# Attention in quads of heads: weighted sums issued two batches at a time, contexts turned in the exponentials' banks, scaled by GpSimd

## The edit

The weighted sums of a quad with a successor are issued two batches at a time, after every second batch of pieces; the ring `c_pt` grows from 8 to 16 tiles. The last quad keeps single sums. The turned context goes into a bank of the pieces' ring, no longer of the units'. ScalarE copies it to SBUF (`c_raw`), VectorE takes the reciprocals of the sums from there, five unit steps later, and GpSimd multiplies into `ctx`. The order of the piece banks is now worked out ahead (`line_up`): each piece or turn takes the bank that was used longest ago, and the last quad has six of them. The last half of all is turned and scaled by VectorE alone, as before.

```diff
         HALF0 = batches.index((0, 3))
+        RAW1 = 4
+        BEHIND = 5
...
-        RING = len(units(range(QH))) + 3
-        assert RING % SLOTS == 0
+        RING = len(units(range(QH))) + 1
...
                     done += on_scalar(m)
...
                 if m == 0 and behind:
+                    yield "last pv", NBATCH - 2
                     yield "last pv", NBATCH - 1
                 if m == 2 and behind:
                     yield "last turn", 1
-                if m:
+                if m and not ahead:
+                    yield "pv", m - 1
+                elif m and m % 2 == 0:
+                    yield "pv", m - 2
                     yield "pv", m - 1
                 if m == HALF0 + 3:
                     yield "turn", 0
...
+        def follows(n):
+            return n < QUADS - 1, n < QUADS - 2, n > 0
+        def slot_of(n, k):
...
+        TAIL = (QUADS - 1, 1)
+        line = {}
+        line_bank = []
+        line_before = []
+        def line_up():
+            used = {bank: None for bank in PIECE_BANKS}
+            for n in range(QUADS):
+                if n == QUADS - 1:
+                    used.update({(before_step(n) + u) % SLOTS: "unit" for u in range(SLOTS)})
+                for what, a in schedule(*follows(n)):
+                    key = {"piece": ("piece", n, a), "turn": ("turn", n, a), "last turn": ("turn", n - 1, a)}.get(what)
+                    if key is None:
+                        continue
+                    bank = min(used, key=lambda b: used[b] if isinstance(used[b], int) else -1)
+                    line[key] = len(line_bank)
+                    line_before.append(used[bank])
+                    used[bank] = len(line_bank)
+                    line_bank.append(bank)
+        line_up()
+        def pieces_done(n, p):
+            return line["piece", n, p] + 1
...
-            pt = sb("c_pt", [P, 2 * QH, 512], stack=sc_)
+            pt = sb("c_pt", [P, PT_RING, 512], stack=sc_)
...
+            raw = sb("c_raw", [P, 2, TILES // 2, QH, HD + 1], stack=sc_)
             c_ld = [sem(f"c_ld{u}") for u in range(4)]
...
                                 d += 1
+                            if m == RAW1 and n:
+                                scale(n - 1, 1)
+                        scale(n, 0)
                         assert d == DIAG
+                    def scale(n, half):
+                        pool.wait_ge(c_rec, n * 2 + half + 1)
+                        from_ = raw[:, half, :, :, :]
+                        to = ctx[:, n // 2, half * 4:half * 4 + 4, n % 2 * QH * HD:(n % 2 + 1) * QH * HD]\
+                            .rearrange("p t (h d) -> p t h d", d=HD)
+                        nc.gpsimd.tensor_tensor(to, from_[:, :, :, 0:HD],
+                                                rec[:, half, :].rearrange("p (t h o) -> p t h o", h=QH, o=1)
+                                                .broadcast_to([P, TILES // 2, QH, HD]), ALU.mult).then_inc(c_ctx, 1)
                     for n in range(0, QUADS):
                         mask(n, 0)
...
+                    def context(n, half):
+                        k = line["turn", n, half]
+                        act.wait_ge(c_sb, k + 1)
+                        if n:
+                            act.wait_ge(c_ctx, n * 2 + half - 1)
+                        c4 = psum[:, line_bank[k], :].rearrange("p (t h w) -> p t h w", h=QH, w=VW)
+                        nc.scalar.activation(raw[:, half, :, :, :], c4[:, :, :, 0:HD + 1],
+                                             ACT.Copy).then_inc(c_ex, 1)
+                    def exponentials(n, p):
+                        m, h = divmod(p, QH)
+                        k = line["piece", n, p]
+                        w = span(*batches[m])[1]
...
+                                             scale=SCALE3).then_inc(c_ex, 1)
+                        if h == QH - 1:
...
+                    def tail_context():
+                        n, half = TAIL
+                        dve.wait_ge(c_tt, 1)
+                        c4 = psum[:, PIECE_BANKS[0], :].rearrange("p (t h w) -> p t h w", h=QH, w=VW)
+                        r4 = rec[:, 2, :].rearrange("p (t h o) -> p t h o", h=QH, o=1)
                         ch.link(nc.vector.reciprocal(r4, c4[:, :, :, HD:HD + 1]))
-                        o = ctx[:, bass.ds(pair, 1), half * 4:half * 4 + 4, i * QH * HD:(i + 1) * QH * HD]\
...
+                    def invert(n, half):
+                        wait_apart(dve, c_ex, line["turn", n, half] + 1, passed_v)
+                        nc.vector.reciprocal(rec[:, half, :].rearrange("p (t h o) -> p t h o", h=QH, o=1),
+                                             raw[:, half, :, :, HD:HD + 1]).then_inc(c_rec, 1)
...
-                                context(pair_last, (u - 1) % 2, a, slot, used)
+                            elif what == "join":
+                                join(n, (n + 1) % 2, used)
+                                continue
                             else:
-                                if what == "join":
-                                    join(n, (u + 1) % 2, used)
+                                if what == "turn":
+                                    due.append((k + BEHIND, n, a))
+                                elif what == "last turn":
+                                    due.append((k + BEHIND, n - 1, a))
                                 continue
                             k += 1
...
+                                invert(*due.pop(0)[1:])
+                        for _, m, a in due:
+                            invert(m, a)
                     for k, unit in list(enumerate(FIRST_UNITS))[HALF_UNITS:]:
...
+                    def turned(n, half, bank):
                         pe.wait_ge(c_oe, n * 2 + (half + 1))
                         for t in range(4):
                             at_ = (half * 4 + t) * P
-                            last = nc.tensor.transpose(psum[:, slot, t * P:(t + 1) * P], ot[:, at_:at_ + P], ident[:, :])
-                        last.then_inc(c_ap, 1)
-                    def piece(n, p, u, behind):
+                            last = nc.tensor.transpose(psum[:, bank, t * P:(t + 1) * P], ot[:, at_:at_ + P], ident[:, :])
+                        return last
+                    def wait_bank(k):
+                        before = line_before[k]
+                        if before == "unit":
+                            pe.wait_ge(c_ac, before_step(QUADS - 1))
+                        elif before is not None:
+                            pe.wait_ge(c_ex, before + 1)
+                        return line_bank[k]
+                    def turn(n, half):
+                        turned(n, half, wait_bank(line["turn", n, half])).then_inc(c_sb, 1)
+                    def piece(n, p, u):
                         m, h = divmod(p, QH)
                         half, j = batches[m]
                         q0, w = span(half, j)
-                        banks = piece_banks(n)
-                        if p >= len(banks):
-                            pe.wait_ge(c_ex, n * PIECES + p - len(banks) + 1)
-                        elif p >= len(PIECE_BANKS):
...
-                        pe.wait_ge(c_ex, n * PIECES + (m + 1) * QH)
+                        pe.wait_ge(c_ex, pieces_done(n, (m + 1) * QH - 1))
                         if m in diags:
                             pe.wait_ge(c_af, n * DIAG + (diags.index(m) + 1) * QH)
...
```

More of the change, by code:

```diff
@@ L1272, in schedule @@
                 for h in range(QH):
-                    if h == 4:
-                        if m == 0 and behind:
-                            yield "last pv", NBATCH - 1
-                        if m:
-                            yield "pv", m - 1
                     yield "piece", m * QH + h
@@ L1294, in layers, with before_step @@
         PIECE_BANKS = (3, 4, 5)
[L1295 to L1311, removed]
+        PT_RING = 4 * QH
+        def follows(n):
+            return n < QUADS - 1, n < QUADS - 2, n > 0
+        def slot_of(n, k):
+            return (before_step(n) + k) % SLOTS
+        def before_step(n):
+            shorter = len(units(range(1))) if n == QUADS - 1 else 0
+            return n * RING + FIRST - shorter
+        TAIL = (QUADS - 1, 1)
[19 more added lines that the diff above has]
+            return line["piece", n, p] + 1
         with ExitStack() as sc_:
@@ L1324, in layers @@
             ot = sb("c_ot", [P, S], stack=sc_)
-            rec = sb("c_rec", [P, 2, TILES // 2 * QH], stack=sc_)
+            rec = sb("c_rec", [P, 3, TILES // 2 * QH], stack=sc_)
+            raw = sb("c_raw", [P, 2, TILES // 2, QH, HD + 1], stack=sc_)
             c_ld = [sem(f"c_ld{u}") for u in range(4)]
@@ L1337, in layers @@
             c_oe = sem("c_oe")
+            c_ctx = sem("c_ctx")
+            c_tt = sem("c_tt")
+            c_rec = sem("c_rec")
             LOADS = STACKS + 1
@@ L1401, in mask @@
                                 p = m * QH + h
```

(107 more changed lines are left out.)

1 line of the change is left out of this document (removed).

## The computation

```python
qkv = hidden_states @ qkv_w + qkv_b
q, k, v = jnp.split(qkv, 3, axis=-1)          # each (b, s, 32, 16)
q = _rope(q, cos, sin)
k = _rope(k, cos, sin)
scores = jnp.einsum('bqhd,bkhd->bhqk', q, k) * scale
scores = scores + (1.0 - causal) * MASK_VAL
probs = jax.nn.softmax(scores, axis=-1)
ctx = jnp.einsum('bhqk,bkhd->bqhd', probs, v).reshape(b, s, e)
return ctx @ out_w + out_b
```

## Where the time went without the edit

| | before |
|---|---|
| time, median of 3 runs (lowest to highest) | 703.06 us (702.08 to 704.8) |
| the profiled execution, its own time | 702.38 us |
| its span on the slowest core, number 4 | 700.7 us |
| spans of the 8 cores | 689.9 to 700.7 us |
| busy: TensorE / VectorE / ScalarE / GpSimd | 591.6 / 494.9 / 277.6 / 239.8 us |
| 400 to 420 us: TensorE / VectorE / ScalarE / GpSimd | 19.13 / 17.01 / 13.85 / 6.82 us |
| 480 to 500 us, the same | 18.99 / 16.90 / 13.55 / 6.25 us |
| 560 to 580 us, the same | 19.09 / 16.96 / 13.15 / 6.68 us |
| 600 to 620 us, the same | 17.67 / 8.57 / 15.67 / 6.90 us |

### Profiler output for the unedited kernel

The page is one execution under the profiler, slowest core; times in us unless marked ns, Lnnn a source line. Parts: engine busy times, 40 slices in busy tenths (PEclk is TensorE's granted clock), DMA queues, the critical chain, the costliest instruction groups (busy, mean ns, idle before and its releaser), DMA issues. The chain is left out here.

```text
span 700.7 us, 10021 instructions; the slowest of 8 cores (689.9 to 700.7 us)
## 1 busy us (share of the span) xinstructions
PE 591.6 (84%) x3288; PEld 347.6 (50%) x3288; DVE 494.9 (71%) x1210; ACT 277.6 (40%) x611; POOL 239.8 (34%) x362
## 2 busy tenths in 40 slices
PE   2589652999999989979756998999999999897986
PEld 1367432979797878868521232333333333323433
DVE  2289998455555487978777786888788888604884
ACT  1142131313131431212210365676677767794222
POOL 0359860304241415636535131323232332334000
PEclk9799885899999999989955698999999999999998
DMA  7702204200000010135548995552707000000000
GB/s 143 258 1 71 78 2 101 103 1 1 0 1 1 1 60 31 61 120 186 175 117 142 170 237 106 76 85 41 121 1 122 2 1 3 3 1 1 0 1 30
DMA packets 46387, 46.55 MB, mean 66 GB/s; under 512 B 7680, under 2 KB 33152, under 8 KB 46336
## 3 DMA queue, kind: packets, MB, share of 16 engines
q1 hardware_dynamic: 46336, 45.92, 28.7%
HBM read 34.70 MB, written 11.01 MB: 65 GB/s over the span
## 5 line engine op out<-in xcount | busy, mean ns | idle before, releaser
L1427 ACT ACTIVATE c_pt<-psum 128x512 f32<-128x512 f32 (+3 forms) x384 | 163.2, 494 | 101.7 <-PE psum L1547 100.0
L1404 POOL TENSOR_SCALAR_AFFINE_SELECT c_pt<-c_pt 128x128 f32<-128x128 f32 x256 | 72.1, 292 | 185.0 <-ACT c_pt L1427 180.2
L173 DVE CUSTOM_DVE_ANT_0 c_junk<-psum,mixed 128x512 bf16<-128x512 f32 (+3 forms) x240 | 111.0, 484 | 29.6 <-PE psum L164 29.2
L164 PE MATMUL psum<-ks,qs 96*128 96x512 bf16 (+3 forms) x288 | 93.4, 347 | 9.4 <-DVE row_mx L176 3.6
L176 DVE TENSOR_REDUCE row_mx<-psum 128x1 f32<-128x512 f32 x128 | 87.7, 685 | 12.5 <-PE psum L164 11.9
L1547 PE MATMUL psum<-qs,ks 99*128 99x512 bf16 (+3 forms) x288 | 82.6, 333 | 4.5 <-DMA qs<-c_mp 3.8
L1562 PE MATMUL psum<-c_pt,vs 128*32 128x512 f32 (+3 forms) x768 | 82.7, 503 | 2.9 <-ACT c_pt L1427 2.0
L1547 PEld LDWEIGHTS psum<-qs,ks 99*128 99x128 bf16 x288 | 26.5, 98 | 62.7 <-ACT c_pt L1427 40.7
L943 POOL TENSOR_TENSOR b_room<-b_room 128x256 f32<-128x256 f32 x32 | 21.3, 669 | 98.5 <-ACT b_room L1007 98.5
L164 PEld LDWEIGHTS psum<-ks,qs 96*128 96x128 bf16 x288 | 28.7, 100 | 49.0 <-DVE row_mx L173 18.8
L446 POOL TENSOR_TENSOR a_prod<-a_qkv 128x2048 f32<-128x2048 f32 x8 | 39.2, 4894 | 40.0 <-DVE a_qkv L350 40.0
(11 more groups left out here) (245 smaller groups left out, 1185.6 us busy)
## 6 DMA issues: line engine op xcount, KB each, us to landing
ks<-k_scr SPq DMA_DIRECT2D x36, 128.0 KB, 4.4
qs<-q_scr SPq DMA_DIRECT2D x36, 128.0 KB, 7.1
v_scr<-b_v SPq DMA_DIRECT2D x8, 512.0 KB, 2.9
vs<-v_scr SPq DMA_DIRECT2D x8, 512.0 KB, 9.6
stage<-in_w SPq DMA_DIRECT2D x6, 512.0 KB, 6.0
stage<-in_up SPq DMA_DIRECT2D x4, 512.0 KB, 9.0
stage<-in_down SPq DMA_DIRECT2D x4, 512.0 KB, 3.3
q_scr<-b_room SPq DMA_DIRECT2D x6, 256.0 KB, 2.9
```

What stands on the lines that cost most here:

```text
L164: return nc.tensor.matmul(psum_part[:, 0:hi - lo], q[0:KR, h, i * P:(i + 1) * P], k[0:KR, h, lo:hi], start=True, stop=True)
L173: return nc.vector.tensor_tensor_reduce(out=junk[:, 0:w], in0=psum_part[:, 0:w], in1=causal[:, 512 - w:512], scale=1.0, scalar=-3.4e38, op ...
L1404: nc.gpsimd.affine_select(out=blk, in_=blk, compare_op=ALU.is_ge, fill=0.0, base=0, pattern=[[1, P]], channel_multiplier=-1).then_inc(c_af, 1)
L1427: nc.scalar.activation(pt[:, p % (2 * QH), 0:w], psum[:, bank, 0:w], ACT.Exp, scale=SCALE3).then_inc(c_ex, 1)
```

## Timing with the edit

New time over old: 1.0121, so slower.

| | before | with the change |
|---|---|---|
| median (lowest to highest) | 703.45 us, 4 runs (702.08 to 704.8) | 712.54 us, 4 runs (710.57 to 715.38) |
| ratio, 95% interval | | 1.0121 (1.0078 to 1.0163) |
| the profiled execution; its slowest core | 702.38 us; 700.7 us | 715.38 us; 713.4 us |
| first piece to last exponential, median of 8 cores | 245.8 us | 253.9 us |
| last exponential to the end, the same | 64.5 us | 65.8 us |

The account below looks back on a forecast made before the run. VectorE was taken to set the pace, with TensorE interrupting it; +10 us for pairing, -9 for the contexts and +5 for the turns gave +6, so 709 us, 8 times in 10 between 696 and 717.

Parts of the forecast that it names:

- VectorE sets the pace and TensorE's sums interrupt it: In the stretch changed: VectorE busy 16.90 of 20 us; twelve interruptions make up roughly 4 us idle of a 28 us quad.
- the second sum of a pair adds 0.9 us instead of 1.00: On TensorE: weighted sums issued in pairs save a turnaround, so the second adds about 0.9 us, an estimate.
- a wide pair stalls VectorE for 1.44 us instead of twice 0.54: With still three unit banks, a wide pair stalls VectorE about 1.44 us where two stalls were 1.08.
- A narrow pair was no longer hidden: Narrow sums, before hidden in the unit banks, would no longer hide when paired; part of +1.5 us a quad.
- +1.5 us a quad for pairing: Longer stalls of wide pairs and narrow sums no longer hidden: +1.5 us a quad, +10 us over seven quads.
- the contexts free VectorE of 1.2 us a quad: Contexts leave VectorE: 425 ns a half gone, with waits 0.6 us a half, 1.2 a quad, about -9 us.
- the turns, set beside pairs, give back 0.35 us each: A context's four transposes beside a pair lengthen VectorE's stall by about 0.35 us each, +5 us over seven quads.
- The last quad was forecast to come out even: In the last quad, sums issued singly, the sixth bank about pays for ScalarE's two copies.
- The way to end faster that the prediction named: Banks seldom drained so deeply, TensorE catches up between pairs, stalls merge without growing: 693 us; faster by over 0.5%, 0.29.

## Looking back

### Why the prediction was right, and where it was off

The main cause of the measured outcome, 712.54 us against 703.45, is the pairing of the weighted sums. Pairing alone, put into the kernel before, took 710.35 us (ratio 1.0102, 1.0068 to 1.0136) and made a quad 1.41 us longer, 30.75 to 32.16 us. With the turns moved away from the sums, pairs took 707.12 us and single sums 697.64, again 1.41 us a quad. The other half of the change, contexts turned in the pieces' ring and scaled by GpSimd, took 701.98 us alone (ratio 0.9987, 0.9959 to 1.0015): 0.40 us a quad won, and no change of the kernel's time that can be told from noise. The two halves leave nothing to add but 0.24 us a quad, by which pairing costs more when a turn stands beside each wide pair (1.65 us instead of 1.41).

- That VectorE sets the pace and TensorE's sums interrupt it: the waits stand where this said. VectorE's idle time in a quad rose from 4.56 us (the prediction had about 4) to 7.13, its busy time fell from 26.19 to 24.87, and the quad grew by 1.25 us. But ScalarE waits after each pair as well, beside the pair with its turn 1.94 us where VectorE waits 1.89, and which of the two costs the time was argued from VectorE's being the busier and not shown. The quad's own length, called 28 us, was 30.75: on core 4 the eight quads ran from about 392 to 636 us, not from about 400 to 620.
- That the second sum of a pair adds 0.9 us instead of 1.00: two sums of 512 columns hold TensorE for 1.85 us, so it adds 0.85. The gain on TensorE was there, and small.
- That a wide pair stalls VectorE for 1.44 us instead of twice 0.54: in the kernel with pairs and the turns apart from the sums, one stalled it for 1.40 us; with the same two sums issued singly it was 0.77 us after the first and nothing after the second. A narrow pair was no longer hidden: that of 384 and 256 columns stalled VectorE for 0.92 us, and the same two sums singly for 0.45. The prediction had +1.5 us a quad for pairing; measured alone it was +1.41.
- That the contexts free VectorE of 1.2 us a quad, waits around a turn included: this is the term that was mis-sized. Moving them took 0.83 us of busy time from VectorE with pairs (25.70 to 24.87) and 0.84 with single sums (26.19 to 25.35), which is the two products of 425 ns and no more. The trace of before has only about 0.1 us of idle time a half in front of the reciprocal and the product, so there was little waiting to win.
- That the turns, set beside pairs, give back 0.35 us each, 0.7 a quad: VectorE's idle time rose by 0.67 us when the contexts were moved in the kernel with pairs (6.46 to 7.13), and by 0.44 with single sums (4.56 to 5.00). The size was right. Moving the turns away from the pairs won 0.51 us a quad of it back.
- So beside pairs the contexts' move won 0.16 us a quad (32.16 to 32.00) where -1.2 + 0.7 = -0.5 was forecast; beside single sums it won 0.40.
- The last quad was forecast to come out even. From its first piece to its last exponential it took 23.1 to 23.3 us before and 23.5 to 24.0 after, a small loss.
- The sum: +6 us forecast, +9 measured. In the prediction's terms a quad grew by 1.41 - 0.83 + 0.67 = 1.25 us, where 1.5 - 1.2 + 0.7 = 1.0 was forecast. Over seven quads that is +8.8 against +7.0; the prediction's +6 comes from rounding its terms to +10, -9 and +5. The attention itself took 8.1 us more (245.8 to 253.9, median of the cores).
- The way to end faster that the prediction named, longer runs between pairs in which the stalls merge without growing, did not come about. With three batches at a time, in one run, the kernel took 701.35 us and a quad 30.96 us, less than with pairs but 0.6 us more than with single sums and the same contexts, and VectorE's idle time was 6.28 us against 5.00. Of its two blocks of 2.50 us one stalled VectorE for 1.31 us and the other for 2.02.

Two guesses on the way were wrong. One was that the banks cover a constant time of each interruption, which forecast 32.8 to 34.5 us a quad for sums three at a time. The other was that a unit issued between the two sums of a pair refills the banks: that kernel took 714.0 us, 33.13 us a quad. Of the 1.04 us a quad between pairs and threes, 0.51 is what the turns cost beside pairs; the rest was read from timelines and not isolated.

### What to carry to other kernels

When one engine in order feeds two others through small rings of banks, its other work is best kept in short pieces, with enough feeding between them to fill the rings. Gathering that work saved a turnaround here (0.15 us) and paid with a longer stall of the fed engine (0.6 us for a wide pair), and moving work off the fed engine did not help while its idle time grew by more. A block of other work cost less away from the next one: two turns of 0.5 us beside single sums cost 0.27 us a quad more than amid a batch of pieces. With the contexts moved, single sums and the turns apart, the kernel took 697.64 us, the fastest here (ratio to before 0.9932, 0.9912 to 0.9952). When a forecast counts on work leaving an engine, take the work's own time from the trace, and add waits only where the trace shows them.

### What the runs showed of the hardware

With the turns apart from the sums, two sums in a row hold TensorE for 1.85 us, from 541.79 to 543.64 in the kernel with pairs, and one alone for 1.00 us, from 535.98 to 536.98 in the kernel with single sums. So leaving the scores for the sums and coming back costs some 0.15 us. The scores use the array with 128 output columns and the sums in four parts of 32. The Trainium skill says in "TensorEngine Tiling (Array Packing)", Key Properties, that a change of tiling mode drains TensorE; this trace agrees in sign with its 0.15 us, but does not separate a drain from the change of data type, which happens at the same moment.

TensorE is shown busy for 30.04 us of the 32.00 us quad, while its weight loads for the units stood waiting for VectorE for 8.9 us in all. The Trainium skill says in "Perfetto Trace Analysis", Tensor Engine Instruction, that the end time of a matmul is estimated by the profiler. The rows here fit: the matmul at 542.99 is shown for 0.38 us, to 543.37, and the sum behind it on the same engine starts at 543.30.

In the profiled execution of the changed kernel two cores, 6 and 7, took 73.4 us from the last exponential to the end, the other six 62.2 to 66.0 us, with the same instructions. The windows of core 7 over that end (length, busy us of TensorE, its weight loads, VectorE, ScalarE and GpSimd, granted clock, DMA share, GB/s):

```profile
660.00:680.00 20.00, 20.00 (x73) 8.78 (x71) 13.93 (x40) 4.09 (x12) 0.00 (x0) 0.81 0.00 1
680.00:700.00 20.00, 17.07 (x72) 7.79 (x71) 11.41 (x34) 4.07 (x9) 0.00 (x0) 0.71 0.00 0
```

In windows of 5 us the granted clock of core 7 is 0.81 in each from 650 to 685 us, so it stood there at 0.81, between the two levels of 1.00 (2.4 GHz) and 0.50 (1.2 GHz), and in the window from 690 to 695 us it is 0.50. In the kept traces only these two cores stay at 0.81; core 4, of the same die, had 1.00 from 640 to 680 us, and core 3 had 1.00 and 0.91 in the two windows above. The same matmuls of 512 fp32 columns (L1988) were 689 ns long on core 7 in the mean and 596 ns on core 0. What sets the 0.81 no run here shows. Those two cores set this one execution's time (713.4 us, where core 3, the next, took 709.9), and none of the conclusions rests on it: they go by quads at a granted clock of 1.00.
